# A new order of steps in a transformer layer with experts, and VectorE's gate sums through two buffers

**Profiler page.** How to read it: one execution, slowest core, us unless ns; L and a number is a source line. 1 busy time by engine, 2 the same in 40 slices (tenths; PEclk the granted TensorE clock), 3 DMA queues, 4 the chain that set the end, 5 groups by cost and what they waited for, 6 DMA issues and landing times.

```text
span 761.9 us, 15999 instructions; the slowest of 8 cores (749.4 to 761.9 us)
## 1 busy us (share of the span) xinstructions
PE 672.0 (88%) x5736; PEld 450.5 (59%) x5736; DVE 345.4 (45%) x904; ACT 279.8 (37%) x482; POOL 238.4 (31%) x225
## 2 busy tenths in 40 slices
PE   2378889899899798999997896999999999995995
PEld 2255566575675565756655473757666575754472
DVE  3446657678587577683876753201001022313200
ACT  3354442641634335515331210333433333431342
POOL 1233132422603523324013133342524334340304
PEclk9997899999999999999999997999999999999998
DMA  8999999999999999999817297979999999999528
GB/s 193 222 214 160 172 157 112 134 157 128 125 142 118 137 151 125 148 104 153 102 57 192 111 198 221 292 110 290 173 285 223 280 235 262 251 234 265 83 52 129
DMA packets 48677, 131.35 MB, mean 172 GB/s; under 512 B 6976, under 2 KB 7360, under 8 KB 48592
## 3 DMA queue, kind: packets, MB, share of 16 engines
q0 software_dynamic: 27984, 64.02, 60.5%
q1 hardware_dynamic: 20176, 65.14, 29.9%
q10 hardware_dynamic: 432, 1.08, 0.5%
HBM read 132.96 MB, written 58.11 MB: 251 GB/s over the span
## 4 chain that ended last, share of the span: by engine, by line
PE 44%; DMA 22%; DVE 13%; issue 11%; ACT 3%; POOL 2%; SPq 2%; DVEq 1%; another core or an unknown queue 1%; POOLq 0%; ACTq 0%
DMA stage<-wl 14%; PE P L711 9%; PE P L727 9%; PE P L675 8%; DMA xr<-x 5%; PE P L631 4%; PE P L516 3%; DMA out<-xr 3%; PE P L687 2%; POOL rstd L1216 2%; DVE u L857 2%; DVE pb L827 2%; DVE stt L777 2%; DVE gate L860 2%; ACT x L1111 1%
## 5 line engine op out<-in xcount | busy, mean ns | idle before, releaser
L711 PE MATMUL P<-xst,ew 128*128 128x288 bf16 x1024 | 136.5, 290 | 9.4 <-DVE xst L1014 9.1
L675 PE MATMUL P<-x2T,wgu_sb 128*128 128x256 bf16 x1024 | 121.4, 277 | 4.0 <-issue 3.5
L711 PEld LDWEIGHTS P<-xst,ew 128*128 128x128 bf16 x1024 | 98.9, 99 | 38.1 <-issue 13.3
L675 PEld LDWEIGHTS P<-x2T,wgu_sb 128*128 128x128 bf16 x1024 | 100.2, 99 | 20.4 <-issue 6.5
L727 PE MATMUL P<-ew,hT 128*128 128x512 bf16 x512 | 111.8, 379 | 0.0
L1014 DVE COPY xst<-P 128x1024 bf16<-128x1024 bf16 (+1 forms) x40 | 25.5, 637 | 154.4 <-PE P L698 150.2
L1216 POOL TENSOR_TENSOR rstd<-gtmp,mhalf 128x16 bf16<-128x16 f32 x16 | 46.7, 2918 | 155.3 <-DVE gtmp L838 155.3
L1147 ACT ACTIVATE hT<-P 128x288 bf16<-128x288 f32 x128 | 51.2, 412 | 106.1 <-PE P L711 99.3
L1261 POOL DMA_INDIRECT out<-yb,meta x32 | 51.1, 1596 | 113.1 <-ACT yb L1158 113.1
L727 PEld LDWEIGHTS P<-ew,hT 128*128 128x128 bf16 x512 | 49.9, 98 | 59.0
L1158 ACT ACTIVATE yb<-P,meta 128x512 f32<-128x512 f32 x64 | 44.0, 687 | 69.2 <-PE P L727 67.4
(11 more groups left out here) (136 smaller groups left out, 849.7 us busy)
## 6 DMA issues: line engine op xcount, KB each, us to landing
wbd<-we POOLq DMA_DIRECT2D x48, 512.0 KB, 51.6
ew<-wbd SPq DMA_DIRECT2D x12, 2048.0 KB, 20.5
stage<-wl SPq DMA_DIRECT2D x16, 1024.0 KB
xr<-x SPq DMA_DIRECT2D x16, 512.0 KB, 17.4
out<-xr SPq DMA_DIRECT2D x16, 512.0 KB, 16.2
wgu_sb<-wgu POOLq DMA_DIRECT2D x1, 4096.0 KB, 59.7
x2rd<-x SPq DMA_DIRECT2D x16, 256.0 KB
w1a_sb<-w1a POOLq DMA_DIRECT2D x1, 2048.0 KB, 29.1
```

The source lines that it names most:

```text
L675: mm = e.matmul(bank[:, GT * j:GT * j + GT], wgu[:, 2048 * k + col:2048 * k + col + 128], x2T[g % 2][:, GT * k:GT * k + GT], start=(k == 0 ...
L711: mm = e.matmul(bank[:, 0:HC], ew[e_ % 3][:, 1024 * k + 128 * f_:1024 * k + 128 * f_ + 128], xst[e_ % 2][:, CAP * k + HC * c:CAP * k + HC ...
```

**Timings so far.**

- median of 3 executions: 767.65 us (766.37 to 770.01)
- profiled execution: 763.49 us
- span of its slowest core: 761.9 us (cores: 749.4 to 761.9)
- TensorE (PE) busy: 672.0 us, 88% of the span
- VectorE (DVE) busy: 345.4 us, 45%
- ScalarE (ACT) busy: 279.8 us, 37%
- GpSimd (POOL) busy: 238.4 us, 31%
- chain that ended last: PE 44%, DMA 22%, DVE 13%, issue 11%

**Computes.**

```python
def attention(x, wq, wk, wv, w1, w2, gn_scale, gn_bias):     # x: a LayerNorm of the input
    q, k, v = (einsum('bsnd,nde->bsne', heads(x), w) for w in (wq, wk, wv))   # 16 heads of 64
    scores = einsum('bsnd,btnd->bnst', q, k) * D             # D: decay by distance, causal
    ret = einsum('bnst,btnd->bsnd', scores, v)
    norm = (ret - mean(ret)) / sqrt(var(ret) + 1e-5)         # of each head
    norm = norm * gn_scale + gn_bias
    gate = x @ w1
    return (gate * sigmoid(gate) + norm) @ w2

def moe(x, router_w, w1, w2, gate_up, down, gate_w):         # x: a LayerNorm of the sum
    probs = softmax(x @ router_w)                            # 8 experts, the best 2 of each token
    routed = sum over the 2 of  prob * (silu(x @ w1[e]) @ w2[e])
    g, u = split(x @ gate_up)
    shared = sigmoid(x @ gate_w) * ((silu(g) * u) @ down)
    return routed + shared

x = x + attention(layernorm(x), ...)
x = x + moe(layernorm(x), ...)
```

**Modification.** The numbers of `AT` are replaced, and so the order of the steps of the first stage. The buffer `u` on VectorE, which holds a product until it is added to the gate, becomes a pair; a "bc" step now issues its two products and then its two sums, where it issued product, sum, product, sum.

```diff
 AT = {
-    "t0": (-0.04, 0.04, 0.25, 0.0, 0.08, 0.6),
-    "t1": [(i + 0.5) / 24 for i in range(24)],
-    "t2": (0.1, 0.3, 0.37, 0.44, 0.51, 0.58, 0.63, 0.69, 0.68, 0.76, 0.74, 0.79, 0.84, 0.87, 0.93, 0.97, 1.05),
-    "b": (0.12, 0.27, 0.42, 0.57, 0.7, 0.8, 0.9, 1.0),
-    "r": (0.08, 0.14, 0.2, 0.36, 0.45, 0.3, 0.55, 0.65, 0.8, 1.1, 1.15, 1.2, 1.25),
-    "c": [(i + 0.5) / 8 for i in range(8)],
+    "t0": (-0.05, 0.162, 0.315, 0.029, 0.166, 0.756),
+    "t1": (0.019, 0.04, 0.041, 0.129, 0.173, 0.177, 0.282, 0.297, 0.357, 0.372, 0.378, 0.447, 0.471, 0.505, 0.597,
+           0.612, 0.622, 0.665, 0.72, 0.721, 0.828, 0.872, 0.959, 0.991),
+    "t2": (0.283, 0.332, 0.339, 0.363, 0.502, 0.625, 0.653, 0.698, 0.662, 0.804, 0.739, 0.863, 0.933, 0.939, 0.989,
+           1.04, 1.051),
+    "b": (0.214, 0.315, 0.345, 0.505, 0.682, 0.86, 0.89, 0.988),
+    "r": (0.052, 0.199, 0.287, 0.431, 0.556, 0.335, 0.601, 0.79, 0.834, 0.87, 1.032, 1.585, 1.614),
+    "c": (-0.63, -0.234, -0.156, 0.049, 0.301, 0.472, 0.473, 0.771),
 }
...
-    ub = al("u", [128, GT], BF16)
+    ub = [al(f"u{i}", [128, GT], BF16) for i in range(2)]
...
-                for j in range(2):
-                    c = 2 * m + j
-                    gv = gate[g % 2][:, GT * c:GT * c + GT]
+                pair = [(2 * m + j, ub[j], gate[g % 2][:, GT * (2 * m + j):GT * (2 * m + j) + GT]) for j in range(2)]
+                for j, (c, u, gv) in enumerate(pair):
+                    e.scalar_tensor_tensor(u[:, :], ret[g % 2][:, GT * c:GT * c + GT], gns[:, c:c + 1],
+                                           bank[:, GT * j:GT * j + GT], ALU.mult, ALU.mult).then_inc(s_u, 1)
+                w.wait_ge(s_u, 12 * g + 3 * m + 1)
+                for j, (c, u, gv) in enumerate(pair):
                     if j:
                         w.wait_ge(s_u, 12 * g + 3 * m + 2)
-                    e.scalar_tensor_tensor(ub[:, :], ret[g % 2][:, GT * c:GT * c + GT], gns[:, c:c + 1],
-                                           bank[:, GT * j:GT * j + GT], ALU.mult, ALU.mult).then_inc(s_u, 1)
-                    w.wait_ge(s_u, 12 * g + 3 * m + 2 * j + 1)
-                    e.scalar_tensor_tensor(gv, ub[:, :], gnb[:, c:c + 1], gv, ALU.add, ALU.add).then_inc(
+                    e.scalar_tensor_tensor(gv, u[:, :], gnb[:, c:c + 1], gv, ALU.add, ALU.add).then_inc(
                         empty(*step)[0] if j else s_u, 1)
```

**Predicted.** The prediction took TensorE to set the pace in the stage of the groups, with the expert stage unchanged. It summed 9 + 2.5 + 2 - 3 = 10.5 us, from 767.65 to about 757 us, range 744 to 769.

**Outcome.** The kernel now needs 3.0% less time.

| | before | changed |
|---|---|---|
| median | 768.83 us (766.37 to 773.27, 4 runs) | 745.33 us (742.98 to 748.25, 4 runs) |
| ratio | 1 | 0.9696 (95% interval 0.9645 to 0.9748) |
| spans of the cores in the profile | 749.4 to 761.9 us | 728.3 to 742.3 us |

The change made the kernel 3.0% faster, by 23.5 us. The two profiled executions lie 19.7 us apart (763.49 and 743.81 us), so the traces can account for that much of it. The page of the changed kernel's slowest core (core 6) begins like this; the shares of the chain are in its fourth part.

What follows compares the result with a forecast made beforehand.

Steps and rivals of the forecast that it cites:

- TensorE's waits are what can be won: Stage of the groups: TensorE sets the pace, so only what it waits for can be won, some 4 us in 60.
- The three waits that the prediction summed: TensorE between 60 and 400 us: turn 10.1 us, second LayerNorm's transpose 4.8, output matmul 3.6, together 18.5 us.
- second transpose: Transpose of the second LayerNorm, waiting 4.8 us: distance 0.13 instead of 0.08 for the first tile should win 2.5 us.
- output matmul: Waiting 3.6 us; standing 0.12 instead of 0.07 of a group behind the last gate sum should win 2 us.
- moving the turn is worth 9 us: Moving the turn from 0.1 to 0.283 of a group removes 9 of its 10.1 us waiting for GpSimd's 1/std.
- three broadcasts close together cost 3 us for banks: Three broadcasts within 0.03 of a group make VectorE lag: 3 us of new waits for banks charged.
- the two buffers count for nothing: VectorE's idle time before sums and products, 11.1 us in 112 operations, is no limit: nothing beyond the output matmul's 2 us.
- earlier casts could delay the input early on: Casts begun earlier delay input and weights between 40 and 100 us, costing 15 us, for 772 us; slower given 0.15.

Runs made afterwards that it cites:

- t2 alone: Kernel before, old order and one buffer, with only t2 (turn, broadcasts, output matmul, second LayerNorm, router matmul) from the new table: 771.80 us beside 772.87, ratio 0.9980.
- t1 and t2: Kernel before, old order and one buffer, with attention (t1) and t2 from the new table: 765.14 us, ratio 0.9950.
- the three without routing: Kernel before, old order and one buffer, with t1, t2 and the shared expert (b) from the new table: 763.07 us beside 772.12, ratio 0.9929.

**Why the prediction had the direction right and the size too small.**

The prediction gave 757 us, a gain of 10.5 us; the change took 745.33 us beside 768.83 for the kernel before, a gain of 23.5 us (ratio 0.9696, 0.9645 to 0.9748). That is 1.3 us inside the lower end of the stated range of 744 to 769 us, and the sum did not lead there: its terms came out as follows.

**The main cause, as the runs show it.** Two things add up. The new order with one buffer took 0.9776 of the time before, the old order with two buffers 0.9910, and 0.9776 x 0.9910 = 0.969, which is what both together measured. The order's share comes from a group of 256 tokens that takes 48.0 instead of 51.1 us, and from 9 us saved between the gate steps of groups 1 and 2, a stretch in which the two buffers have a part too. It does so by the four parts attention (t1), norm and output (t2), shared expert (b) and routing (r) together: these four took 0.9785, whereas t2 alone took 0.9980, t1 and t2 0.9950, and the three without routing 0.9929. A new order also gives each later step another PSUM bank, which no run separated from the order itself.

**That TensorE's waits are what can be won: right for the larger part.** The three waits that the prediction summed (turn, second transpose, output matmul), 18.5 us between 60 and 400 us, fell to 1.3 us in the list of that stretch. Over the whole first stage TensorE's idle time fell from 68.5 to 54.2 us, and its busy time, which the sum left alone, from 394.7 to 388.9 us (median of the cores).

**That moving the turn is worth 9 us: the wait went, the gain did not follow from it.** With the turn (the transpose of the heads' 1/std) alone moved, TensorE's wait there was gone and the kernel was 4 us faster (0.9948, 0.9917 to 0.9978). All of TensorE's waits between 60 and 400 us were 27.7 us before and 28.0 us then (mean of the cores): 4.7 us now lay at the broadcasts, which had come to stand right behind the turn, and 3.7 us at transposes that waited for ScalarE's copies (one core). The 4 us showed up as shorter busy time in the first stage (394.7 to 390.7 us), not as less waiting. The prediction priced a wait by its own row, as if what comes after were ready. A step that is moved away from what feeds it comes nearer to what hangs on it. In the kernel before, two blocks of 32 matmuls of the shared expert stand between the turn and the first broadcast; with the turn alone moved both stand in front of it and nothing between; in the changed kernel one stands in front and one between. With the old positions of t2 put back into the new surroundings the three waits grew to 44.3 us and the kernel took 1.0523 of the time before.

**That three broadcasts close together cost 3 us for banks: not shown.** In the changed kernel the broadcasts wait 0.9 us once between 60 and 400 us (slowest core), and two stops of 7.1 us at the shared expert have no cause named, one of them behind the last group's broadcasts. The new waits that can be read are elsewhere: the router's matmul waits 8.1 us for ScalarE's copy and the head statistics 3.6 us. The router's matmul of a group's second tile now has two short steps between it and the transpose that feeds it, where it had a down step of 8 matmuls, the head statistics and one short step before; why the head statistics wait was not looked into by a run.

**That the two buffers count for nothing, since VectorE is no limit: this step failed.** They are worth 6.9 us in the old order (0.9910, 0.9878 to 0.9943). The prediction had both rows for it: the output matmul waits for VectorE's last sum, and VectorE idles about 0.1 us before each operation. But it took the idle time as all that can be won, and it averaged over the groups. In the trace two dependent operations start 0.58 us apart, two independent ones 0.40 us, less than the 0.48 us that one takes; so one broadcast falls from 2.24 to 1.66 us. And an engine that is busy for 72% of the time on average was the last to finish in two places: in the last group, where four broadcasts follow one another, and in the first, where no shared-expert step stands among them. TensorE waits for the last sum there, 3.7 us in the first and 3.1 us in the last group in the median of the cores, and 1.4 and 0.4 us with the two buffers.

**What the clock added, which the sum left out.** The 32 matmuls of the shared expert that followed the turn's wait of 1.93 us took 5.32 us, and the next 32 took 3.66 us, in the kernel before (core 7):

```profile
149.40 0.27 PE L610 MATMUL P<-eye_sb,rstd 128*16 128x128 bf16 x2 [1.93 <-POOL rstd L1216]
149.83 5.32 PE L675 MATMUL P<-x2T,wgu_sb 128*128 128x256 bf16 x32
...
156.32 3.66 PE L675 MATMUL P<-x2T,wgu_sb 128*128 128x256 bf16 x32
```

The granted clock of that stretch and of the next:

```profile
149.00:155.20 6.20, 5.80 (x38) 4.52 (x39) 1.03 (x7) 4.26 (x8) 4.95 (x7) 0.72 1.10 186
155.20:160.00 4.80, 4.80 (x58) 4.22 (x56) 3.91 (x15) 2.10 (x3) 2.75 (x4) 1.00 0.98 118
```

Behind that wait TensorE ran part of the time at the lower of its two clock levels (1.2 against 2.4 GHz), and the pause cost 1.7 us on top of its own length. A similar pause in the next group, 1.59 us, was followed by 3.66 us for the 32 matmuls, so not each one does. Two such levels are what the Trainium skill states (TensorE: Matmul & The Clock Gate, Part 1: The HAM clock gate); these rows agree. Between groups 1 and 2, TensorE's time inside its steps fell from 37.9 to 32.5 us for the same matmuls (median of the cores, from the first to the last weight load of each step), and the granted clock of that stretch rose from 0.87 to 1.00: some 5 of the 9 us saved there. The prediction looked at this part of the trace (from 40 to 100 us, 46.67 us busy in 60, at a clock of 0.85) only as a danger; most of the largest single gain, the 9 us between groups 1 and 2, lay there.

**That earlier casts could delay the input early on: not borne out.** From 40 to 100 us TensorE was busy for 50.66 us, where it had been 46.67. What did come is a delay late in the stage. On core 7 of the changed kernel VectorE waits 7.70 us for a block of the input, and TensorE stops behind it:

```profile
288.58 1.28 DVE L779 BATCH_NORM_STATS2 stt<-xr 128x6 f32<-128x512 f32 x2 [7.70 <-DMA xr<-x]
```

The median of the cores takes 51.7 us from group 5 to 6 instead of 48, so some 4 us of the gain went there. With the old casts and the four new parts a group was held up as well (51.6 us from group 4 to 5), so the early casts are not needed for it; the kernel before has such a wait of VectorE on two of its cores (3.4 and 1.8 us). What holds the load was not separated by a run.

**What to carry to other kernels.**

A wait on the pacing engine is worth only what does not come back at the next steps: before pricing a moved step, list the pacing engine's steps between it and each step that feeds it or hangs on it, and look for an engine that may use the pause to catch up. Price the clock too: a stretch with many pauses can lose as much in slower matmuls as in the pauses themselves. An average share of 72% says nothing of the places where an engine finishes last; look for the one where its work comes in a row, and take the start-to-start time of its instructions there, not the idle time. Parts of a tuned order are tried together, since one part put into other surroundings measured anything from no gain to a loss of 5%.

**What the runs showed of the hardware.**

Independent operations of VectorE overlap: with the products and sums of a broadcast paired, starts lie 0.40 us apart at 0.48 us each, against 0.58 us apart where each waits for the one before (median over all broadcasts of all cores). The Trainium skill (VectorE: DVE Perf Modes, The DRAIN you can't avoid) says that "A next op that is not held starts earlier", with which this agrees. The same section found eight copies to take as long with a semaphore after each as with one after the last, and says that the semaphore "costs nothing extra here". In this kernel an operation that waits for the result before it starts 0.19 us later than one that does not, so that finding does not carry over to such a wait.
